# The opening of a two-layer graph kernel: scalar engine's order, order of the products of G, number of identity products

## The chip, the cores and the metric

The kernel runs on the eight cores of one Trainium2 chip, each core with one of the eight batch elements and a copy of the adjacency matrix and the weights. The cores do not exchange anything. The metric is the device time in microseconds (us) of the slowest core. A core has a matrix engine (PE in the profile; PEld is its weight load), a vector engine (DVE), a scalar engine (ACT), a general engine (POOL) and SP, which here only issues transfers.

## The reference, cut to what matters

```python
def _L0_gnn_ref(neuron_states, adjacency, Wq, Wk, Wv):        # x: (8, 1024, 256)
    q = jnp.einsum('bnd,ed->bne', neuron_states, Wq)
    k = jnp.einsum('bnd,ed->bne', neuron_states, Wk)
    v = jnp.einsum('bnd,ed->bne', neuron_states, Wv)
    rel = jnp.einsum('bnd,bmd->bnm', q, k)
    rel = adjacency.T[None, :, :] * rel
    rel = rel / jnp.linalg.norm(rel, axis=2, keepdims=True)
    return jnp.einsum('bnm,bmd->bnd', rel, v)

x = _layernorm(x + _L0_gnn_ref(x, adj, ...))
x = _layernorm(x + _L1_gnn_ref(x, adj, ...))      # 8 heads of masked softmax attention
```

The change touches only the beginning of layer 0. There the kernel does not form q and k: it forms A0 = Wq'Wk once ("the setup product"), then G = A0' xT, and then rel from G and xT.

## The kernel before, in words

All input arrives by transfers which SP issues in one fixed order: Wq and Wk of layer 0 (semaphore `w0_in`), pieces 0 and 1 of xT (`xT_in[p]`; a piece is 256 of the 1024 columns), then, once `w0_in` is complete, Wv of layer 0, piece 2, then piece 3 behind a wait for piece 0, then, behind a wait for piece 1, the three weights of layer 1, and the adjacency matrix in four parts of 1 MB, with x and the biases between its two column halves. SP does not wait for any compute engine in this stretch.

The layer 0 products are done in a split format: each operand is copied into a "high" half by ACT and the remainder, the "low" half, is formed by DVE (operand minus high half). A product then takes three passes: high x high, low x high, high x low. Index r stands for the half of A0, k for that of xT. A0, xT (per piece), Wv, G, v0 and rel all go through this pair of engines. Each engine runs its instructions strictly in the order in which the program writes them.

The order of the opening on each engine:

- PE: WARM = 8 products of the identity with itself (line 591, results unused), the setup product (four products with 256 columns, line 598, into the banks SUMS and SUMS + 1), `rewarm(6)` (six more identity products, line 605), `project_g(0)` (the first half of G, in two pieces of 256 columns with `rewarm(3)` between them, line 623), `values0` (v0 for all rows, line 640, in four pairs of row tiles), `rel_tiles(0)` (line 585), `project_g(1)` (line 623), `out_tiles(0)` (line 585), and so on. [...]
- ACT: the high half of A0 (line 907, behind `setup_pe`), xT pieces 0 and 1 (line 903), Wv (line 911), xT pieces 2 and 3, G, v0.
- DVE: the low half of A0 (line 1065, behind `setup_high`), of xT pieces 0 and 1 (line 1060), of Wv (line 1069), of pieces 2 and 3, G, v0 and the weights of layer 1; then, tile by tile, the mask on rel (line 1102, behind the adjacency transfer) and its low half (line 1052).

PSUM has a ring of six banks for these jobs in a list order (`JOBS`): a job may start when the one six places earlier has been emptied by DVE (`drained`). So tile 6 of rel waits for tile 0 to be emptied, and `project_g(1)` asks, ahead of its first product, for tiles 2 and 3 of rel to be emptied. Later stages (the second half of layer 0, then attention in 64 units of 128 rows and one head) follow in a fixed order on every engine.

Of the kernel before, what the change touches and what calls it, by code (L numbers as in the profile page):

```python
# [32 lines left out]
P = 128  # L33
C = D // P
# [11 lines left out]
EPS = 1e-5  # L46
QSCALE = -1.0 / float(np.sqrt(np.float32(HD)))
RING = 6
WARM = 8
REWARM = (6, 3)  # L50
SUMS, COLS = 6, 7
PV_BATCH = 2
LAST = GROUPS - 1
# [13 lines left out]
PAIRS = T // 2  # L67
# [68 lines left out]
def build(nc, x, xt, adj, wq0, wk0, wv0, wq1, bq1, wk1, bk1, wv1, bv1, wo1, bo1, out):  # L136
    with ExitStack() as ctx:
        def sb(name, shape, dt=F32):
            return ctx.enter_context(nc.sbuf_tensor(name, shape, dt))

        def sem(name):
            return ctx.enter_context(nc.semaphore(name))
# [3 lines left out]
        def overlay(size, *sets):  # L146

            found = []
            for one in sets:
                with ExitStack() as place:  # L150
                    for name, shape, dt in one:
                        found.append(place.enter_context(nc.sbuf_tensor(name, shape, dt)))
            sb(sets[0][0][0] + "_place", [P, size])
            return found
# [3 lines left out]
        A0 = sb("A0", [P, 2, C, D], F32R)  # L158
# [36 lines left out]


        pt, nr, rel, xT, v0l, k1, G, _, x1Tb = overlay(
            2 * HPG * T * GQ + NRING * N,
            [("pt", [P, 2, HPG, T, GQ], F32), ("nr", [P, NRING, N], F32)],
            [("rel", [P, 2, T, HALF], F32R),  # L200
             ("xT", [P, 2, C, N], F32R),
             ("v0l", [P, T, D], F32R),
             ("k1", [P, 2, N], F32),
             ("G", [P, 2, C, HALF], F32R)],

# [43 lines left out]
        setup_high = sem("setup_high")  # L249
        setup_low = sem("setup_low")  # L250
# [8 lines left out]
        xT_high = sem("xT_high")  # L259
        xT_low = sem("xT_low")  # L260
# [88 lines left out]
        def load_q(sp, g):  # L349

            _, hg, q0, _, _ = unit(g * UPG)
            for j in range(HPG):
                for r, src in enumerate((qhi, qhi, qlo)):
                    sp.dma_start(QS[r * HD:(r + 1) * HD, g % 2, j, :],
                                 src[j * HD:(j + 1) * HD, hg, q0:q0 + GQ]).then_inc(qs_in[g % 2][j], 16)

        def raw_home(name):

            _, h, w = name
            hg, q = divmod(w, 2)  # L360
            cols = slice(h * HALF, (h + 1) * HALF)
            t = T // 2 + 2 * (RAW.index(name) % 2)
            raw = xs[:, t:t + 2].rearrange("p t d -> p (t d)")
            return (raw, qhi[:, hg, cols], qlo[:, hg, cols]) if q else (raw, k1[:, 0, cols], k1[:, 1, cols])
# [199 lines left out]
        def _(pe):  # L564
            mm = nc.tensor.matmul
# [9 lines left out]
            def start_job(name):  # L575

                i = INDEX[name]
                if i >= RING and name not in LATE:
                    wait_drained(JOBS[i - RING])
                return PS[:, bank(name)]  # L580
# [8 lines left out]
            pe.wait_ge(consts, 6)  # L589
            for _ in range(WARM):  # L590
                mm(PS[:, SUMS, 0:P], ident[:], ident[:], start=True, stop=True)  # L591

            def setup():

                pe.wait_ge(w0_in, 16 * 2)
                for c in range(C):
                    for m in range(C):
                        last = mm(PS[:, SUMS + m, 0:D], w0[:, 0, c, m * P:(m + 1) * P], w0[:, 1, c, :],  # L598
                                  start=(c == 0), stop=(c == C - 1))
                last.then_inc(setup_pe, 1)  # L600

            def rewarm(times):

                for _ in range(times):
                    mm(PS[:, FIRST_BANK - 1, 0:P], ident[:], ident[:], start=True, stop=True)  # L605

            def project_g(h):

                pieces = PAIRS // 2 if h == 0 else 1
                width = HALF // pieces  # L610
                to = [start_job(("G", h, m)) for m in range(C)]
                for p in range(pieces):
                    if p:
                        rewarm(REWARM[1])
                    cols = slice(h * HALF + p * width, h * HALF + (p + 1) * width)
                    for k in range(2):
                        pe.wait_ge((xT_high, xT_low)[k], C * (p + 1) if h == 0 else C * PAIRS)
                        for c in range(C):
                            for m in range(C):
                                for r in range(2 - k):  # L620
                                    if h == p == k == c == m == 0:
                                        pe.wait_ge((setup_high, setup_low)[r], 1)
                                    last = mm(to[m][:, p * width:(p + 1) * width],  # L623
                                              A0[:, r, c, m * P:(m + 1) * P], xT[:, k, c, cols],
                                              start=(k == c == r == 0), stop=(k == 1 and c == C - 1))
                                if k == 1 and c == C - 1 and p == pieces - 1:
                                    last.then_inc(bank_filled, 1)

# [13 lines left out]
                last.then_inc(bank_filled, 1)  # L642

            setup()
            rewarm(REWARM[0])
            project_g(0)
            for p in range(T // 2):
                values0(p)
# [72 lines left out]

            rel_tiles(0, range(T))
            project_g(1)
            wait_drained(("v0", T // 2 - 1))
            out_tiles(0)
# [127 lines left out]
            for u in range(UNITS):  # L853
                g, r = divmod(u, UPG)
# [30 lines left out]
        def _(act):  # L885
# [12 lines left out]
            def high_xT(p):  # L898

                cols = slice(2 * p * P, 2 * (p + 1) * P)  # L900
                act.wait_ge(xT_in[p], 16)
                for c in range(C):
                    act.activation(xT[:, 0, c, cols], xTin[:, c, cols], ACT.Copy).then_inc(xT_high, 1)


            act.wait_ge(setup_pe, 1)
            act.activation(A0[:, 0], PS[:, SUMS:SUMS + C, 0:D], ACT.Copy).then_inc(setup_high, 1)
            high_xT(0)
            high_xT(1)
            act.wait_ge(wv0_in, 16)  # L910
            act.activation(wv0T[:, 0], w0[:, 2], ACT.Copy).then_inc(wv0_high, 1)
# [100 lines left out]
            for u in range(UNITS):  # L1012
                g, r = divmod(u, UPG)
# [316 lines left out]
```

## Time and profile before

| | |
|---|---|
| median of three runs | 230.27 us (230.13 to 230.34) |
| profiled execution, its own time | 230.38 us |
| span of its slowest core (core 2) | 228.3 us (the eight cores: 227.4 to 228.3) |
| time outside of that span | 2.1 us |
| PE / DVE / ACT / POOL busy | 97% / 76% / 69% / 34% of the span |
| chain that ended last, by engine | PE 92%, ACT 4%, DVE 2% |

The profile is of one execution. A row of the timeline gives the start, the duration from the first start to the last end, the engine, the line and how many instructions it merges. Start times are from the span's start of the core in question. Matrix products are pipelined: a row's duration is longer than the distance to the next one's start, and it is the distance that counts in a dense stretch.

### The profile page before, as it was taken

The page shows a single profiled execution, that of the slowest core. Times are in us where ns is not written, and L with a number is a line of the kernel's source. Part 1 is how long each engine was busy: PE and PEld are TensorE (multiplying, and loading weights), DVE is VectorE, ACT ScalarE, POOL GpSimd, SP SyncE. Part 2 cuts the span into 40 slices and gives each one's busy share as a digit, 9 for nine tenths or more (in the row PEclk, how much of TensorE's full clock was granted, in tenths as well). Part 3 has the DMA queues.
Part 4 walks back from the last instruction along what each step waited for, and adds up shares of the span by engine and source line. Part 5 has one row for each costly group of instructions (what it writes and reads, how often), then busy time and mean ns, then how long its engine had stood idle before and what let it go on. Part 6 is the DMA issues. An engine that isn't in the chain of part 4 may idle for free.

```text
span 228.3 us, 4775 instructions; the slowest of 8 cores (227.4 to 228.3 us)
## 1 busy us (share of the span) xinstructions
PE 220.8 (97%) x1820; PEld 172.8 (76%) x1820; DVE 173.6 (76%) x320; ACT 157.9 (69%) x279; POOL 77.4 (34%) x97
## 2 busy tenths in 40 slices
PE   7999999999999999999999999999999999999991
PEld 7898889988999888666666766767667677666780
DVE  0468980588716778999889899898998888986864
ACT  2465885067830518999989899889889887876600
POOL 8100681178513906034231121320310310570352
PEclk9999999999999999999999999999999999999998
DMA  5798991000044342871110010110110100010012
GB/s 163 152 287 277 309 252 38 0 1 0 6 104 102 71 115 46 185 169 49 31 46 14 23 47 3 35 37 0 47 26 6 49 17 3 0 46 3 3 46 93
DMA packets 14214, 16.56 MB, mean 73 GB/s; under 512 B 2928, under 2 KB 10608, under 8 KB 14192
## 3 DMA queue, kind: packets, MB, share of 16 engines
q1 hardware_dynamic: 14000, 16.00, 26.0%
q10 hardware_dynamic: 192, 0.26, 0.5%
q8 instruction: 14, 0.23, 0.4%
q14 instruction: 8, 0.07, 0.1%
HBM read 8.39 MB, written 1.05 MB: 41 GB/s over the span
## 4 chain that ended last, share of the span: by engine, by line
PE 92%; ACT 4%; DVE 2%; issue 0%; POOL 0%; POOLq 0%; DVEq 0%
PE PS L766 26%; PE PS L585 24%; PE PS L780 12%; PE PS L753 12%; PE PS L704 4%; PE PS L623 3%; ACT nr L994 3%; PE PS L640 2%; PE PS L800 2%; PE PS L591 2%; PE PS L598 1%; ACT pt L1026 1%; PE PS L605 1%; PE PS L687 1%; PE PS L665 1%; PE PS L810 1%
## 5 line engine op out<-in xcount | busy, mean ns | idle before, releaser
L1196 DVE CUSTOM_DVE_ANT_0 nr<-PS,negmask 128x1024 f32<-128x1024 f32 x64 | 78.0, 1218 | 4.3 <-PE PS L753 3.0
L994 ACT ACTIVATE nr<-nr,least 128x1024 f32<-128x1024 f32 x64 | 73.5, 1148 | 7.8 <-DVE least L1196 7.1
L766 PEld LDWEIGHTS PS<-ident,nr 128*128 128x128 f32 x512 | 55.0, 141 | 22.8 <-issue 11.9
L766 PE MATMUL PS<-ident,nr 128*128 128x128 f32 x512 | 70.7, 279 | 0.7 <-ACT pt L1026 0.5
L1281 DVE COPY pt<-PS 128x512 f32<-128x512 f32 x56 | 38.6, 689 | 10.7 <-PE PS L766 10.3
L1026 ACT ACTIVATE pt<-PS 128x512 f32<-128x512 f32 x64 | 38.0, 593 | 12.1 <-PE PS L766 11.2
L753 PE MATMUL PS<-KS,QS 128*128 128x512 f32 x128 | 45.2, 434 | 0.1
L518 POOL TENSOR_TENSOR rrow<-rowsum,minus 128x8 f32<-128x8 f32 (+1 forms) x8 | 12.5, 1562 | 58.9 <-ACT nr L994 58.9
L780 PE MATMUL PS<-pt,vs 128*32 128x256 f32 x448 | 30.2, 385 | 0.0
L585 PE MATMUL PS<-v0h,rel 128*128 128x256 f32 x128 | 23.8, 284 | 0.0
L780 PEld LDWEIGHTS PS<-pt,vs 128*32 128x32 f32 x448 | 11.6, 109 | 15.0 <-issue 10.0
L585 PE MATMUL PS<-G,xT 128*128 128x512 f32 x96 | 22.4, 391 | 0.0
L585 PEld LDWEIGHTS PS<-G,xT 128*128 128x128 f32 x96 | 17.8, 188 | 3.6
L933 ACT ACTIVATE rel<-PS 128x512 fp32r<-128x512 f32 x16 | 9.7, 604 | 15.6 <-DVE PS L1102 15.2
L585 PEld LDWEIGHTS PS<-v0h,rel 128*128 128x128 f32 x128 | 20.2, 191 | 0.1
L753 PEld LDWEIGHTS PS<-KS,QS 128*128 128x128 f32 x128 | 19.5, 191 | 0.4 <-issue 0.3
L585 PE MATMUL PS<-v0l,rel 128*128 128x256 f32 x64 | 18.1, 283 | 0.0
L469 POOL TENSOR_TENSOR QO<-QO,sq 128x512 f32<-128x512 f32 x12 | 15.5, 1295 | 3.1 <-ACT sq L937 1.7
L1052 DVE TENSOR_TENSOR rel<-PS,rel 128x512 fp32r<-128x512 f32 x16 | 11.0, 689 | 3.1 <-ACT sq L937 3.1
L994 ACT ACTIVATION_READ_ACCUMULATOR nr<-nr,least 128x1 f32 x64 | 12.4, 193 | 0.0
L585 PEld LDWEIGHTS PS<-v0l,rel 128*128 128x128 f32 x64 | 12.2, 191 | 0.1
L535 POOL CAST qlo<-QO 128x256 fp32r<-128x256 f32 x7 | 2.8, 400 | 24.0 <-DVE QO L1206 24.0
(114 smaller groups left out, 271.4 us busy)
## 6 DMA issues: line engine op xcount, KB each, us to landing
negmask<-in_adj SPq DMA_DIRECT2D x4, 1024.0 KB, 14.0
KS<-k SPq DMA_DIRECT2D x16, 128.0 KB
QS<-QO SPq DMA_DIRECT2D x48, 32.0 KB, 1.8
KS<-k SPq DMA_DIRECT2D x20, 64.0 KB, 2.0
xTin<-in_xT SPq DMA_DIRECT2D x4, 256.0 KB, 5.8
xs<-in_x SPq DMA_DIRECT2D x1, 1024.0 KB, 13.7
QS<-qlo SPq DMA_DIRECT2D x24, 32.0 KB, 1.9
out<-x SPq DMA_DIRECT2D x3, 256.0 KB, 2.2
```

The lines of the kernel that those rows point to most:

```text
L469: pool.tensor_tensor(sums, sq[:, (i - 1) % SQ] if m == 1 else sums, sq[:, i % SQ], ALU.add) \
L518: pool.tensor_tensor(rrow[:, cols], rowsum[:, units], minus[:, cols], ALU.pow).then_inc(rrow_ready, 1)
L585: last = mm(to, stationary(r), moving(k), start=first and n == 0, stop=final and n == 2)
L753: last = mm(PS[:, 2 * (u % 2) + h], QS[:, g % 2, j, qi * P:(qi + 1) * P].bitcast(F32R), (KS1 if hg else KS0)[:, j, h * HALF:(h + 1) * HALF ...
L766: last = nc.tensor.transpose(PS[:, 4 + k, i * P:(i + 1) * P], nr[:, u % NRING, t * P:(t + 1) * P], ident[:])
L780: last = mm(PS[j * HD:(j + 1) * HD, SUMS, 0:GQ], vs[:, t, h * HD:(h + 1) * HD], pt[:, g % 2, j, t, :], start=(t == 0), stop=(t == T - 1))
L933: act.activation(rel[:, 0, m, :], PS[:, bank(("rel", h, m))], ACT.Copy).then_inc(high, 1)
L994: act.activation(nr[:, u % NRING], nr[:, u % NRING], ACT.Exp, bias=least[:, u:u + 1], scale=-1.0, accum_out=rowsum[:, u:u + 1]).then_inc(p ...
L1026: act.activation(pt[:, g % 2, j, 0:TH, qi * P:(qi + 1) * P], PS[:, 4].rearrange("p (t q) -> p t q", q=P), ACT.Copy).then_inc(pt_a, 1)
L1052: v.tensor_tensor(dst, PS[:, bank(name)], hi.bitcast(F32), ALU.subtract) \
L1196: v.tensor_tensor_reduce(out=nr[:, u % NRING], in0=PS[:, k:k + 2].rearrange("p k n -> p (k n)"), in1=negmask[:, q0 // P + qi], scale=1.0, ...
L1281: v.tensor_copy(pt[:, g % 2, j, TH:T, qi * P:(qi + 1) * P], PS[:, 5].rearrange("p (t q) -> p t q", q=P)).then_inc(pt_b, 1)
```

## The change

ACT makes the high half of xT piece 0 before the high half of A0 rather than after it. `project_g` goes through its passes one operand pair at a time (all blocks of high A0 x high xT, then all of low A0 x high xT, then all of high A0 x low xT), with the wait for an operand ahead of its pass; the number of products and their sums are the same. There are 7 identity products in front of the setup product instead of 8, 2 instead of 6 behind it, and none between the two pieces of the first half of G, where there were 3.

```diff
-WARM = 8
-REWARM = (6, 3)
+WARM = 7
+REWARM = 2
...
                 for p in range(pieces):
-                    if p:
-                        rewarm(REWARM[1])
                     cols = slice(h * HALF + p * width, h * HALF + (p + 1) * width)
-                    for k in range(2):
-                        pe.wait_ge((xT_high, xT_low)[k], C * (p + 1) if h == 0 else C * PAIRS)
+                    for k, r in ((0, 0), (0, 1), (1, 0)):
+                        if r == 0:
+                            pe.wait_ge((xT_high, xT_low)[k], C * (p + 1) if h == 0 else C * PAIRS)
+                        if h == p == k == 0:
+                            pe.wait_ge((setup_high, setup_low)[r], 1)
                         for c in range(C):
                             for m in range(C):
-                                for r in range(2 - k):
-                                    if h == p == k == c == m == 0:
-                                        pe.wait_ge((setup_high, setup_low)[r], 1)
-                                    last = mm(to[m][:, p * width:(p + 1) * width],
-                                              A0[:, r, c, m * P:(m + 1) * P], xT[:, k, c, cols],
-                                              start=(k == c == r == 0), stop=(k == 1 and c == C - 1))
+                                last = mm(to[m][:, p * width:(p + 1) * width],
+                                          A0[:, r, c, m * P:(m + 1) * P], xT[:, k, c, cols],
+                                          start=(k == c == r == 0), stop=(k == 1 and c == C - 1))
...
             setup()
-            rewarm(REWARM[0])
+            rewarm(REWARM)
             project_g(0)
...
+            high_xT(0)
             act.wait_ge(setup_pe, 1)
             act.activation(A0[:, 0], PS[:, SUMS:SUMS + C, 0:D], ACT.Copy).then_inc(setup_high, 1)
-            high_xT(0)
             high_xT(1)
```

## Rows read from the trace of the kernel before

**Rows 1.** Span and mean granted clock of two of the eight cores.

```profile
core 2: 228.3 us, clock 0.995
...
core 4: 227.4 us, clock 0.993
```

**Rows 2.** Timeline of PE on core 2 to 24 us: start, duration, line, count.

```profile
1.52 3.79 PE L591 MATMUL PS<-ident 128*128 128x128 f32 x16 [1.52 <-POOL ident L453]
5.10 3.16 PE L598 MATMUL PS<-pt 128*128 128x256 f32 x8
8.10 1.50 PE L605 MATMUL PS<-ident 128*128 128x128 f32 x12
9.56 1.69 PE L623 MATMUL PS<-xT,A 128*128 128x256 f32 x12
11.08 0.83 PE L605 MATMUL PS<-ident 128*128 128x128 f32 x6
11.67 1.67 PE L623 MATMUL PS<-xT,A 128*128 128x256 f32 x12
13.17 5.82 PE L640 MATMUL PS<-wv0T,xT 128*128 128x256 f32 x48
18.83 5.39 PE L585 MATMUL PS<-G,xT 128*128 128x512 f32 x23
```

**Rows 3.** Timeline of ACT, DVE and SP's issues on core 2 to 16 us.

```profile
4.85 0.37 SPq L387 DMA_DIRECT2D pt<-in_L_gnn_Wv  x1
4.89 2.97 PEld L598 LDWEIGHTS PS<-pt 128*128 128x128 f32 x8
...
5.26 1.37 SPq L380 DMA_DIRECT2D xTin<-in_xT  x2
...
8.30 0.60 ACT L907 ACTIVATE A<-PS 128x512 fp32r<-128x512 f32 x1 [6.16 <-PE PS L598]
...
8.79 1.32 ACT L903 ACTIVATE xT<-xTin 128x256 fp32r<-128x256 f32 x4
8.93 0.69 DVE L1065 TENSOR_TENSOR A<-PS,A 128x512 fp32r<-128x512 f32 x1 [8.93 <-ACT A L907]
...
9.54 1.42 DVE L1060 TENSOR_TENSOR xT<-xTin,xT 128x256 fp32r<-128x256 f32 x4
...
10.87 0.69 DVE L1069 TENSOR_TENSOR wv0T<-pt,wv0T 128x512 fp32r<-128x512 f32 x1
```

**Rows 4.** Lines of PE to 16 us, core 2: duration ns min/median/max, first and last start.

```profile
L591 PE MATMUL PS<-ident x16: 421/421/580, 1.5 to 4.9; 128*128 128x128 f32 x16
...
L598 PE MATMUL PS<-pt x8: 379/634/634, 5.1 to 7.9; 128*128 128x256 f32 x8
...
L605 PE MATMUL PS<-ident x18: 271/275/275, 8.1 to 11.6; 128*128 128x128 f32 x18
```

**Rows 5.** Timeline of PE on core 4 to 24 us.

```profile
5.09 2.26 PE L598 MATMUL PS<-pt 128*128 128x256 f32 x8
...
17.91 6.30 PE L585 MATMUL PS<-G,xT 128*128 128x512 f32 x27
```

**Rows 6.** Timeline of DVE on core 2, then of SP, DVE and PE on core 3.

```profile
21.64 1.29 DVE L1102 TENSOR_TENSOR PS<-PS,negmask 128x512 f32<-128x512 f32 x2
...
5.06 2.33 SPq L380 DMA_DIRECT2D xTin<-in_xT  x2
...
22.12 1.30 DVE L1102 TENSOR_TENSOR PS<-PS,negmask 128x512 f32<-128x512 f32 x2 [0.50 <-DMA negmask<-in_adj]
...
27.63 0.68 DVE L1052 TENSOR_TENSOR rel<-PS,rel 128x512 fp32r<-128x512 f32 x1
...
28.73 2.96 PE L623 MATMUL PS<-xT,A 128*128 128x512 f32 x12
```

**Rows 7.** Stretches near the end, core 2: length, busy by engine, granted clock, DMA.

```profile
225.00:226.00 1.00, 0.00 (x0) 0.00 (x0) 0.29 (x2) 0.00 (x0) 0.65 (x2) 1.00 0.15 49
226.00:227.00 1.00, 0.00 (x0) 0.00 (x0) 0.17 (x1) 0.00 (x0) 0.00 (x0) 0.56 0.33 114
```

## Prediction, made before the changed kernel was run

> **What bounds the kernel now.** I read the spans of the cores first, then the timeline of PE over the opening, then ACT, DVE and SP over the same stretch, then the durations of PE's lines, and last the two places where a gain of the opening could be lost again.
>
> The chain that ended last is 92% PE, so an opening that PE finishes earlier is worth having if nothing else stands in its way. PE has no break from 1.52 us to the rel products at 18.83 us [rows 2], but not all of this is useful: 8.10 to 9.56 and 11.08 to 11.67 are identity products. Behind them stand real waits, which the filler hides. The products of G start at 9.56. The high half of A0 was there at 8.30 + 0.60 = 8.90, but ACT makes xT piece 0 only after it: four copies at 8.79 with 1.32 us in all, a pitch of about 0.31 and 0.41 for one, so the second of piece 0 ends at 8.79 + 0.31 + 0.41 = 9.51 [rows 3], and PE starts 0.05 later. So the order on ACT sets the start of G, and the three identity products between the pieces set that of its second piece.
>
> That earlier means shorter is seen by comparing two cores of the same execution. On core 4 the rel products start at 17.91, on core 2 at 18.83, 0.92 later [rows 2, 5]; the spans are 227.4 and 228.3, 0.9 apart [rows 1]. A shift of the whole opening passes through to the end one for one, at least to this size. The cause of that shift is the matrix clock. The granted-clock column shows full speed from the start, but the rows don't: the same identity product takes 421 ns early and 271 later, and the setup products 634 early and 379 late [rows 4]. That is the 1.2 GHz level, then 2.4. On core 2 it rises within the setup products, which take from 5.10 to 8.10; on core 4 they are over about 0.9 sooner, with all before them at equal times [rows 2, 5].
>
> **The change, part by part** (core 2, the slowest).
>
> *One identity product fewer in front.* Two of sixteen rows between 1.52 and 5.10 [rows 2], 0.224 us each: up to 0.45. But the setup product needs Wq and Wk, and SP, which waits for the same two, issues its next transfer at 4.85 [rows 3]. PE's first weight load of the setup product comes at 4.89 already [rows 3]. Hence it moves only to the arrival: 0.03, and the rest becomes a break of 0.37 us in PE's work. The bounds are 0 and 0.45; I take 0.03, since this row is the same semaphore.
>
> *ACT takes xT piece 0 first.* It has arrived before 6.63, when the issue that waits for it was already over [rows 3]. ACT has been idle for 6.16 us ahead of 8.30, so the 0.72 us of these two copies lie in idle time, done by 7.4, and the copy of A0 stays at 8.30. On core 3 the piece came later, before 5.06 + 2.33 = 7.39 [rows 6], so the copy of A0 can slip there by some tenths; that core has slack (its copy of A0 comes early because its clock rose early, as on core 4). The cost on core 2 is 0. The other pieces follow A0 at once: piece 1 ends where piece 0 ended before, 9.51, 0.6 earlier than now.
>
> *G by operand.* The pitch of a product of G is 1.50 / 12 = 0.125 (11.67 to 13.17, [rows 2]). Now step by step: high A0 at 8.90, PE starts the four high x high at 8.95, to 9.45. Low A0 comes from DVE at 8.93 + 0.69 = 9.62 [rows 3], so PE waits 0.22 and does the next four 9.67 to 10.17. Low xT piece 0 is DVE's next work: four at 9.54 in 1.42, a pitch of 0.33, so the second ends at 9.54 + 0.33 + 0.42 = 10.29; PE does the last four 10.34 to 10.84. DVE is now what sets the pace, and PE waits 0.5 for A0, 0.22 and 0.17. The new order of products removes a wait in the middle of a group: with the old order the second product would ask for low A0, and the first group would stand until 9.67; all eight would end at 10.67 instead of 10.17, so the new order is worth 0.5 of what follows.
>
> *No filler between the pieces.* Piece 1 has its high half at 9.51 and its low half at 9.54 + 1.42 = 10.96, while its first eight products last until 11.84. So twelve products without a wait: 10.84 to 12.34. Two identity products instead of six behind the setup product (0.43 instead of 1.3 us at full clock) only fill a wait: from 8.10 they end by 8.55, ahead of 8.95. If PE's clock were still low there they would take 0.9 and end at 9.0, which also costs next to nothing.
>
> *Sum.* v0 starts at 12.34 instead of 13.17: 0.83, with the 0.03 of the first part 0.86. v0 needs low Wv, which is there at 10.87 + 0.69 = 11.56 [rows 3]. It then runs 5.66 us without a wait as before, and rel starts at about 17.97. That is 230.38 - 0.86 = 229.5 for the profiled execution, and since that one was 0.1 above the median, 229.4 for the median.
>
> *What is late next.* The adjacency transfer doesn't move. On core 3 DVE had to wait for it: masking starts at 22.12. From there DVE empties tile 3 of rel at 27.63 + 0.68 = 28.31, 6.2 after the mask's start, and the second half of G, which needs that, started at 28.73, with 0.4 us to spare [rows 6]. So core 3 can gain only about 0.4 there. It would still be no later than core 2, for core 3 ran 1.0 ahead of it (second half of G at 28.73; on core 2, 18.83 + 10.9 = 29.73). On core 2 masking starts at 21.64 without such a wait: emptied by 27.85, against 29.73 - 0.86 = 28.87. Cover of 1.0 remains. The last term is the clock near the gaps: it is still full at 225 to 226, a whole microsecond without a product, and falls only in the next one [rows 7]. Breaks of 0.2 to 0.5 us with work between them don't look like enough to lower it.
>
> The Trainium skill ("TensorE: Matmul & The Clock Gate", "What's actually happening") says that the low clock is the default, that sustained activity releases it, and that the moment varies with the phase in which a run begins. The different ends of the setup product on cores 2 and 4 agree with that. By this rule a break just ahead of the rise speaks against the shorter warm-up; applied to the sum, it would take the gain away as rival B does.
>
> **Rivals.**
>
> A. *Forecast: the opening is 0.8 to 1.1 shorter on the slowest core, and this reaches the end.* 229.1 to 229.6; chance 0.76. The upper gain is for a core whose weights are there when the shorter warm-up ends: the setup product starts 0.45 earlier, but the rise stays where it is in time, so that what is saved behind it are the same products at twice the pace, 0.22: 0.83 + 0.22 = 1.05.
>
> B. *The rise of the clock comes late, since PE now stands still for 0.37 us before it.* Before, the rise on core 2 came at about 7.66: the eight rows of the setup product take 3.00 us from 5.10 [rows 2], which is six at the slow pitch of 0.43 and two at 0.22. PE's first work is at 1.52, 6.1 earlier. If the rise came as far behind the end of the break, at 5.07, it would be at 11.2. All setup products are then slow, ending at 8.3, A0 is copied to 9.1, and the products of G run at half speed, 0.25 each: 8.4 of them until 11.2, the other 15.6 by 0.125, end at 13.15. That is where v0 starts now: 230.3, no change. For it: nothing in the trace shows a rise after a break. Against it: the break is short beside the work around it, and [rows 7] shows that the clock tolerates gaps once high. Chance 0.12.
>
> C. *The same, but every later break counts too.* From the last one, at 10.34, the rise would come at 16.4. G then takes 24 x 0.25 = 6.0 from 9.1 to 15.1, five of v0's 48 products are slow until 16.4, 43 follow at 0.118: rel starts at 21.5 instead of 18.83, 2.7 later. 233.0. It decides against the change as soon as the rise comes later than 11.2 us on any one core, as the metric is the slowest. At low clock the breaks behind the setup product close by themselves (above, 9.0 against 9.1), which speaks against it. Chance 0.05.
>
> D. *A transfer takes over on the slowest core.* If the adjacency comes at 22.9 or later on a core with a late clock, the second half of G starts at 29.1 and more instead of 28.87, and the gain shrinks to 0.4 or 0.6: 229.7 to 229.9. The eight cores had it by 22.1 at the latest, and then on an early core. A late piece 0 of xT would do the same above 7.6 us. Chance 0.05; something that I don't see, 0.02.
>
> **How the numbers follow.** A change under 0.2% (0.46 us) can't be told from none here. A counts as faster, B as the same, C as slower; D is half and half. Faster 0.79, same 0.14, slower 0.07. Time: 229.4. Range: A with the scatter of single runs (0.1 either way) gives 229.0 to 229.7; with D and the near side of B it reaches 230.1.
>
> **What would show it.** In the changed kernel: the identity rows in front are fourteen; the setup product starts within 0.05 of where it did on cores where SP's issue comes at 4.85, and its slow and fast durations change over between 6 and 7.7 us; two xT copies on ACT at 6.2 to 7.5, ahead of A0's; v0 starts 4.0 us after A0's copy does instead of 4.87; DVE's masking has more waits for the adjacency; PE has no new wait ahead of the second half of G on the slowest core. Wrong would be: 634 ns rows or products of G at a pitch of 0.25 beyond 8 us (B or C), or a PE wait near 28 us on the slowest core (D).

## The result

The changed kernel takes 229.47 us (median of 22 executions, lowest 229.14) against 230.26 for the kernel before in the same comparison (22 executions). The ratio is 0.9968, 95% interval [0.9955, 0.9981]: faster by 0.32%, 0.8 us at the medians. The forecast was 229.4. Executions in which the cores of a die ran at a lower granted clock (one of these 22 and two of the kernel before) are left out of the ratio and of the counts below, as they are for the other kernels.

The spans of the cores in the profiled execution:

```profile
core 0: 227.5 us, clock 0.997
core 1: 225.9 us, clock 0.994
...
die 0 (median of its cores): 226.5 us, clock 0.995
die 1 (median of its cores): 227.0 us, clock 0.994
```

The slowest core went from 228.3 [rows 1] to 227.5. Core 1 is 1.6 us faster than core 0; before, the eight cores lay within 0.9. That wider spread is the second half of this story.

PE on core 0, the slowest, to 30 us (each identity product and each of the four setup products shows as two rows, as in x14 for 7 products):

```profile
1.52 3.35 PE L591 MATMUL PS<-ident 128*128 128x128 f32 x14 [1.52 <-POOL ident L453]
5.04 3.25 PE L598 MATMUL PS<-pt 128*128 128x256 f32 x8 [0.17 <-DMA pt<-in_L_gnn_Wk]
8.13 0.61 PE L605 MATMUL PS<-ident 128*128 128x128 f32 x4
9.07 3.47 PE L621 MATMUL PS<-xT,A 128*128 128x256 f32 x24 [0.33 <-ACT A L906]
12.38 5.76 PE L638 MATMUL PS<-wv0T,xT 128*128 128x256 f32 x48
17.98 11.07 PE L585 MATMUL PS<-G,xT 128*128 128x512 f32 x48
28.89 1.32 PE L621 MATMUL PS<-xT,A 128*128 128x512 f32 x5
```

Against [rows 2] the setup product starts 0.06 sooner (5.04), now behind a wait for its weights, v0 0.79 sooner (12.38 for 13.17) and rel 0.85 sooner (17.98 for 18.83). There is no wait ahead of the second half of G.

SP, ACT and DVE of the same core over the opening:

```profile
5.01 0.37 SPq L387 DMA_DIRECT2D pt<-in_L_gnn_Wv  x1
...
6.35 0.72 ACT L901 ACTIVATE xT<-xTin 128x256 fp32r<-128x256 f32 x2 [4.19 <-DMA xTin<-in_xT]
...
8.33 0.60 ACT L906 ACTIVATE A<-PS 128x512 fp32r<-128x512 f32 x1 [1.26 <-PE PS L598]
...
8.82 0.71 ACT L901 ACTIVATE xT<-xTin 128x256 fp32r<-128x256 f32 x2
8.96 0.69 DVE L1063 TENSOR_TENSOR A<-PS,A 128x512 fp32r<-128x512 f32 x1 [8.96 <-ACT A L906]
...
9.56 1.42 DVE L1058 TENSOR_TENSOR xT<-xTin,xT 128x256 fp32r<-128x256 f32 x4
```

ACT copies piece 0 at 6.35 in what was idle time, then waits 1.26 for the setup product. DVE does what it did in [rows 3], at the same distance behind ACT.

A measure serves for all that follows. The start of A0's copy on ACT depends on when the weights arrive and when the matrix clock rises. What comes after, up to v0, does not, unless a piece of xT or Wv comes late or the clock is still low when G starts; the few cores where that happened are named below. So I call the distance from the start of A0's copy to the start of v0 "the lead": 13.17 - 8.30 = 4.87 before, 12.38 - 8.33 = 4.05 after (4.01 to 4.05 on all eight cores). It shows to some hundredths what one edit does, where the time of the slowest of eight cores scatters by several tenths.

What is lost or won before the rel products stays so to the end. From the start of the rel products to the end of the span it is 209.4 to 209.9 us on every core of all the profiles below and of the kernel before, early and late cores alike. The scatter between cores is made in the opening.

### The profile page after: what moved, and what is told of

The parts are those of the page before. It is cut to its first block, busy times and chain, and to the rows that moved or that the text cites. A ratio compares the mean times of both kernels' runs of the same rounds, so it can differ in the third digit from the quotient of the medians.

```text
span 227.5 us, 4743 instructions; the slowest of 8 cores (225.9 to 227.5 us)
## 1 busy us (share of the span) xinstructions
PE 219.4 (96%) x1804; PEld 170.9 (75%) x1804; DVE 173.9 (76%) x320; ACT 157.8 (69%) x279; POOL 77.5 (34%) x97
## 3 DMA queue, kind: packets, MB, share of 16 engines
HBM read 8.39 MB, written 1.05 MB: 41 GB/s over the span
## 4 chain that ended last, share of the span: by engine, by line
PE 90%; ACT 4%; DVE 2%; DMA 2%; issue 0%; POOLq 0%; SPq 0%; POOL 0%; DVEq 0%
PE PS L764 26%; PE PS L585 24%; PE PS L778 12%; PE PS L751 12%; PE PS L702 4%; PE PS L621 3%; ACT nr L992 3%; PE PS L638 2%; PE PS L798 2%; DMA pt<-in_L_gnn_Wk 2%; PE PS L598 1%; ACT pt L1024 1%; PE PS L685 1%; PE PS L663 1%; PE PS L808 1%; DVE x L1140 1%
## 5 line engine op out<-in xcount | busy, mean ns | idle before, releaser
L1024 ACT ACTIVATE pt<-PS 128x512 f32<-128x512 f32 x64 | 38.0, 594 | 12.0 <-PE PS L764 11.2
```

The source lines that it names most:

```text
L1024: act.activation(pt[:, g % 2, j, 0:TH, qi * P:(qi + 1) * P], PS[:, 4].rearrange("p (t q) -> p t q", q=P), ACT.Copy).then_inc(pt_a, 1)
```

## The experiments

Each kernel was executed 11 or 12 times beside the kernel before on the same chip. They went in three sets of four on three different chips, the kernel before having there a median of 230.36 (first set), 230.38 (second) and 230.18 (third). Medians are compared within a set.

### First set: one part at a time

**ACT's order alone, in the kernel before.**

```diff
+            high_xT(0)
             act.wait_ge(setup_pe, 1)
             act.activation(A0[:, 0], PS[:, SUMS:SUMS + C, 0:D], ACT.Copy).then_inc(setup_high, 1)
-            high_xT(0)
             high_xT(1)
```

> The kernel before with one edit: ACT makes the high half of xT piece 0 ahead of that of A0. All identity products and the old product order stay. Theory (the parts only work together): the first product of G waits for the six identity products (12 rows from 8.10, ending near 9.4) instead of xT, then for low A0 near 9.67, so v0 starts 4.8 us after the start of A0's copy instead of 4.87; time within 0.1 of the kernel before. Rival (the ACT order alone was the bound): v0 starts some 4.3 after A0's copy and the time falls by 0.5.

Measured: 230.44, ratio 1.0003 [0.9978, 1.0028], lead 4.85 to 4.89. G starts 1.06 behind A0's copy instead of 1.26 on six of the eight cores (0.98 and 0.82 on the others), and all of it is lost again at v0. The order of ACT, which removes the most visible wait of the kernel before, is worth nothing by itself, since the filler and DVE come next.

**All but ACT's order.** The changed kernel with `high_xT(0)` behind A0's copy again.

```diff
-            high_xT(0)
             act.wait_ge(setup_pe, 1)
...
+            high_xT(0)
             high_xT(1)
```

> The changed kernel with ACT's old order (A0 before xT piece 0). Theory: G starts at 9.56 again, the eight products of the first two passes end at 10.56, low xT is there by 10.3, so G's two pieces run without a wait to 12.56: v0 starts 4.26 us after A0's copy starts (4.05 in the changed kernel), time 0.2 above the changed kernel, 0.6 below the kernel before. Rival (ACT's order is most of the gain): 4.65 or more, time 0.2 to 0.3 below the kernel before.

Measured: lead 4.19 to 4.21 on seven of the eight cores (4.61 on the other, whose Wv came late), so ACT's order is worth 0.17 beside the other parts. The time did not follow: 230.14, ratio 0.9982 [0.9958, 1.0006], with executions from 229.33 to 231.04. The profiled one is the latest of them (231.04): its core 7 has 229.0, the others 227.6 or less.

```profile
5.87 3.78 PE L598 MATMUL PS<-pt 128*128 128x256 f32 x8 [0.99 <-DMA pt<-in_L_gnn_Wk]
```

**Filler between the pieces.**

```diff
                 for p in range(pieces):
+                    if p:
+                        rewarm(3)
```

> The changed kernel with three identity products put back between the two pieces of G. Theory: nothing hides them, so v0 starts 4.05 + 0.6 = 4.65 us after A0's copy starts and the time is 0.2 to 0.25 below the kernel before. Rival (the filler lay in a wait that comes back without it): as the changed kernel, 0.8 below.

Measured: lead 4.69 to 4.72, as forecast, but the time is 230.99, ratio 1.0017 [0.9993, 1.0041]: 0.6 above the kernel before, where 0.2 below was expected. The lead is 0.17 better than before and the time is worse. So something outside the lead had become worse. Its profiled execution has a core that shows it (core 5, span 229.3; the other seven 227.1 to 228.1):

```profile
1.52 3.35 PE L591 MATMUL PS<-ident 128*128 128x128 f32 x14 [1.52 <-POOL ident L453]
5.66 3.75 PE L598 MATMUL PS<-pt 128*128 128x256 f32 x8 [0.79 <-DMA pt<-in_L_gnn_Wk]
...
10.19 2.04 PE L623 MATMUL PS<-xT,A 128*128 128x256 f32 x12 [0.33 <-ACT A L908]
```

The rows of the setup product on that core:

```profile
L598 PE MATMUL PS<-pt x8: 604/634/792, 5.7 to 8.8; 128*128 128x256 f32 x8
```

The weights came at 5.63 (SP's next issue). PE stood still for 0.79 us, and then all eight rows ran at the 1.2 GHz level (minimum 604 ns; 379 is a row at 2.4 GHz, as in [rows 4]). A0's copy starts at 9.45. On core 2 of the kernel before it started at 8.30. Core 7 of the run before this one shows the same: weights at 5.84, a break of 0.99, no fast row, A0's copy at 9.69.

**The old order of products.**

```diff
-                    for k, r in ((0, 0), (0, 1), (1, 0)):
+                    for k in range(2):
...
+                                for r in range(2 - k):
```

> The changed kernel with the old order of products in G (for each block high A0, then low A0). Theory: the first product runs at 8.95, the second waits for low A0 until 9.67, then 23 products at 0.125 without a wait: v0 starts 4.25 us after A0's copy, time 0.2 above the changed kernel. Rival (the order is worth the 0.5 by which the first eight products end sooner): 4.55, time 0.5 above the changed kernel.

Measured: lead 4.17 to 4.21, so the order of products is worth 0.16; the rival's 4.55 is out. Time 230.16, ratio 0.9986 [0.9963, 1.0009]: a cluster from 229.67 to 229.79, where the theory has it, and six of eleven executions at 230.1 to 231.2.

After this set the question was no longer what the lead is made of but where the tail came from. All kernels of it but the first have 7 identity products in front.

### Second set: the tail, and what sets the lead

**The changed kernel again**, without an edit.

> The changed kernel once more, as the reference for the others of this set. v0 starts 4.03 us after A0's copy. The last set of kernels, all with 7 identity products in front, had many executions 0.5 to 1.4 us above their lowest cluster. Theory (the tail belongs to the shorter warm-up: a core whose Wq and Wk land late stands still, and its clock rises later): here too, on this chip, a third of the executions or more lie above 229.9. Rival (the tail came from those edits or from chance): at most one in ten, as in the kernel before.

Measured: 230.00, ratio 0.9991 [0.9976, 1.0007], executions from 229.53 to 231.34, seven of twelve above 229.9. The tail is the changed kernel's own. On this chip its gain is 0.4 at the median and can't be told from none by the ratio.

**Eight identity products in front.**

```diff
-WARM = 7
+WARM = 8
```

> The changed kernel with the eighth identity product put back in front. Theory: the typical core loses up to 0.2, since its setup product starts up to 0.4 later at low clock, but the late cores don't, so the lowest cluster is 0 to 0.1 higher than the changed kernel's and the tail is thin as in the kernel before: median 229.5, no worse than the changed kernel on the same chip. Rival (the product fewer is a gain): median 0.15 to 0.2 higher than the changed kernel.

Measured: 229.70, ratio 0.9974 [0.9959, 0.9988], executions from 229.52 to 230.14. The lowest is that of the changed kernel (229.52 and 229.53) and the tail is gone. The lead is 4.01 to 4.05, with 4.37 on one core whose Wv came late.

**DVE makes low xT piece 0 first**, with 8 in front.

```diff
-WARM = 7
+WARM = 8
...
-                    for k, r in ((0, 0), (0, 1), (1, 0)):
+                    for k, r in ((0, 0), (1, 0), (0, 1)):
...
+            low_xT(0)
             dve.wait_ge(setup_high, 1)
             v.tensor_tensor(A0[:, 1], PS[:, SUMS:SUMS + C, 0:D], A0[:, 0].bitcast(F32), ALU.subtract).then_inc(setup_low, 1)
-            low_xT(0)
```

> As the kernel with 8 identity products and the changed rest, and DVE makes the low half of xT piece 0 ahead of that of A0 (both its inputs are there while DVE idles), with high A0 x low xT as the second pass of G and low A0 as the third. Theory (DVE sets the pace behind A0's copy): PE runs eight products from 0.72 behind A0's copy without a wait, low A0 is there in time, and all 24 take 3.0: v0 starts 3.65 us after A0's copy instead of 4.03, time 0.35 to 0.4 less than with the old DVE order. Rival (something else bounds the pieces): 4.03 and no gain.

Measured: lead 3.64 to 3.67, as forecast. The 24 products of G now run without a wait; its core 3:

```profile
7.37 0.76 DVE L1058 TENSOR_TENSOR xT<-xTin,xT 128x256 fp32r<-128x256 f32 x2 [7.37 <-ACT xT L901]
7.55 0.58 ACT L906 ACTIVATE A<-PS 128x512 fp32r<-128x512 f32 x1
...
8.16 0.69 DVE L1064 TENSOR_TENSOR A<-PS,A 128x512 fp32r<-128x512 f32 x1
...
8.27 3.08 PE L621 MATMUL PS<-xT,A 128*128 128x256 f32 x24 [0.73 <-ACT A L906]
```

Time 229.50, ratio 0.9969 [0.9951, 0.9987], lowest 228.94 where the changed kernel's is 229.53: 0.5 below it at the median, 0.2 below the kernel with 8 and the changed rest. Two of twelve executions are late (230.4 and 231.41). Core 4 of the profiled one shows one way for that to happen:

```profile
4.94 1.89 PE L598 MATMUL PS<-pt 128*128 128x256 f32 x8
5.00 3.09 SPq L380 DMA_DIRECT2D xTin<-in_xT  x2
...
7.72 0.72 ACT L901 ACTIVATE xT<-xTin 128x256 fp32r<-128x256 f32 x2 [5.59 <-DMA xTin<-in_xT]
...
8.35 0.58 ACT L906 ACTIVATE A<-PS 128x512 fp32r<-128x512 f32 x1
```

All of the setup product was done by 6.83, but ACT stood waiting for piece 0 of xT until 7.72, with A0's copy queued behind it. This is the price of the new order on ACT: it makes A0's copy, and not only G, depend on a transfer. The copy could have started near 6.9, when the product was done; at 8.35 the core is one of the two slowest of this execution (227.2).

**Six identity products behind the setup product.**

```diff
-REWARM = 2
+REWARM = 6
```

> The changed kernel with 6 identity products behind the setup product instead of 2. Theory (DVE sets the pace there, so the filler is nearly hidden): G starts 1.1 us after A0's copy instead of 0.74, but v0 starts only 0.05 to 0.1 later than 4.03 behind it; time as the changed kernel. Rival (filler costs what it takes): v0 0.36 later, time 0.35 above.

Measured: G starts 1.05 or 1.06 behind A0's copy on six cores, and the lead is still 4.04 or 4.05 there. The filler of four products is hidden, for DVE sets the pace. The time, 230.74, ratio 1.0020 [0.9999, 1.0042], misses both expectations. It has 7 in front, and half of its executions are in the tail. Core 0 of its profile, span 228.7, where the other seven have 226.2 to 227.5:

```profile
5.43 3.78 PE L598 MATMUL PS<-pt 128*128 128x256 f32 x8 [0.56 <-DMA pt<-in_L_gnn_Wk]
...
9.01 1.85 PE L605 MATMUL PS<-ident 128*128 128x128 f32 x12
...
9.25 0.60 ACT L906 ACTIVATE A<-PS 128x512 fp32r<-128x512 f32 x1 [1.48 <-PE PS L598]
```

The same picture again: weights at 5.40, a break of 0.56, the setup product takes 3.82 to A0's copy, and part of the filler is slow too, so that it now costs 0.24 of lead (4.28).

### Third set: the break, more and less

**Four identity products in front.**

```diff
-WARM = 7
+WARM = 4
```

> The changed kernel with 4 identity products in front instead of 7. PE's first work ends near 3.6 us, the weights land at 4.2 to 5.7, so every core has a break of 0.6 to 2 us. Theory (a break ahead of the setup product delays the rise of the clock): on most cores all eight rows of the setup product are at 634 ns, A0's copy starts 3.8 us after the weights, near 8.7 on the typical core and beyond 9.3 on the slowest, median 230.8 or more. Rival (the rise goes by the time since PE's first work or is chance): setup rows mixed as in the changed kernel, median 229.5 to 230.0.

Measured: six of the eight cores have all eight rows at the low level, on the other two one or two rows reach the high level. Core 0, PE and then its setup product:

```profile
1.52 2.08 PE L591 MATMUL PS<-ident 128*128 128x128 f32 x8 [1.52 <-POOL ident L453]
4.84 3.78 PE L598 MATMUL PS<-pt 128*128 128x256 f32 x8 [1.25 <-DMA pt<-in_L_gnn_Wk]
8.42 1.06 PE L605 MATMUL PS<-ident 128*128 128x128 f32 x4
9.40 3.46 PE L621 MATMUL PS<-xT,A 128*128 128x256 f32 x24
```

```profile
L598 PE MATMUL PS<-pt x8: 631/631/792, 4.8 to 8.0; 128*128 128x256 f32 x8
```

With a break ahead of it the setup product takes 3.82 from its start to A0's copy on five of these six cores (4.08 on core 7, where piece 0 of xT was late too), and 3.45 and 3.56 on the other two; in the kernel before, which had no break, it took 2.2 to 3.2. All profiles together show the mechanism: no setup row was fast on nine cores, and each of them had stood still for 0.56 to 1.74 us just before. On all cores without a wait for the weights of 0.48 or more, at least one row was fast. The rival, that the rise goes by the time since PE's first work, is out: that work began at 1.52 in both kernels. In the kernel before the setup rows were fast by 7.9 on every core; here five cores still ran slow identity rows behind the setup product, to 8.4 us and later. The size was forecast wrong: 230.29, ratio 1.0005 [0.9995, 1.0015], against 230.8 or more. By the time G starts, at 9.40, the clock is up (24 products in 3.30, a lead of 4.04), so there the loss ends with the setup product. On core 2 it goes on into G: G starts at 8.78, its first six or so products are still slow, and the lead is 4.37. On the other seven cores the lead is 4.03 to 4.07. At the median the four products taken away cost 0.7 against the kernel with 8 and the changed rest on this chip (229.59, below), which is the whole gain and no more.

**Seven identity products in front, in the kernel before.**

```diff
-WARM = 8
+WARM = 7
```

> The kernel before with one edit: 7 identity products in front instead of 8. v0 starts 4.87 us after A0's copy as before. Theory: the lowest executions are 0.1 or less under those of the kernel before, and a third or more lie over 230.8, where the kernel before has one in ten: median 230.4 to 230.8. Rival (one product fewer is harmless or a gain): median 230.1 to 230.3 and a thin tail.

Measured: 230.21, ratio 1.0010 [0.9996, 1.0025], lead 4.86 to 4.89 on seven cores. Three of eleven executions are above 230.8 (230.89, 230.97, 231.75); the highest of 35 of the kernel before on this chip was 230.78. That is less than the third that was expected, and median and tail both lie where the rival had them. In this kernel the product fewer isn't shown to do harm. This execution's slowest core (229.0) has another cause, and shows that not every late core is one of the clock: piece 0 of xT came near 9.4, and G started at 10.25 where A0's copy had been at 7.04. On its cores 1 and 3 the weights came late as well (breaks of 0.57 and 0.48), and the setup rows were fast almost at once.

```profile
9.47 1.44 ACT L903 ACTIVATE xT<-xTin 128x256 fp32r<-128x256 f32 x4 [1.84 <-DMA xTin<-in_xT]
```

**No identity product behind the setup product**, 8 in front.

```diff
-WARM = 7
-REWARM = 2
+WARM = 8
+REWARM = 0
```

> The changed kernel with 8 identity products in front and none behind the setup product. PE then stands still from the setup product's end to the high half of A0, 0.75 us. Theory (a short break behind the rise costs nothing; filler there is hidden): as with 8 and 2, median 229.7, v0 4.03 behind A0's copy. Rival (the two products keep the clock up): products of G at half speed on some cores, v0 more than 4.2 behind A0's copy there, median above 230.

Measured: 229.59, ratio 0.9978 [0.9959, 0.9998], lead 4.03 or 4.04 on all eight cores. The break of 0.75 us behind the rise costs nothing.

**Nine in front, low xT first.** The kernel of the second set with `WARM = 9`.

> The kernel with DVE's low half of xT piece 0 first, with 9 identity products in front instead of 8. Theory: the setup product starts at 5.3 instead of 5.1, which costs 0.1 to 0.2 where the clock rises late and nothing where the weights land late; in return fewer cores have a break, so the tail is thinner: lowest execution 229.1, median 229.5, none above 230.5. Rival (8 was enough, the rest is transfer times): median 0.1 to 0.2 higher than with 8, with the same tail.

Measured: 229.32, ratio 0.9967 [0.9952, 0.9982], lowest 228.70, ten of eleven executions at 229.62 or below, one at 230.94. A twelfth took 232.67, because one core had 230.6 where the others had 227.3 or less; ratio and counts leave it out. So the expectation of none above 230.5 failed, and nine products do not end the tail. Lead 3.65 to 3.67. No core of the profiled execution waits for its weights (they came at 4.16 to 5.09, the setup product starts at 5.5). It is 0.9 below the kernel before at the median, the most of all kernels here. The one with 8 in front had 0.88 on its chip, so that 8 and 9 can't be told apart.

### The tail, counted

Call an execution late when it is more than 1.0 us above the lowest of its kernel in its set. With 7 identity products in front: 3 of 21 (the changed kernel's first comparison), 3 of 12 (again), 4 of 11, 6 of 12, 4 of 11, 6 of 12 and 3 of 11: 29 of 90. With 8 or 9: 1 of 11, 0 of 11, 2 of 12, 1 of 11, 1 of 11, and the kernel before 2 of 35, 3 of 34 and 1 of 35: 11 of 160. The execution at 232.67 would make it 12 of 161.

These groups differ in more than the products in front, so compare like with like. In the changed kernel and its variants it is 26 of 79 with 7 and 4 of 45 with 8 or 9, which is hardly chance. The strictest pair, where nothing else differs and the chip is the same, is 3 of 12 against 0 of 11, which can be chance; so can 3 of 11 against 1 of 35 for the kernel before. That the tail belongs to the product taken away in front is therefore likely and not shown by a single edit.

Of the late executions with 7 in front four have a profile. In three (the kernel with ACT's old order, the one with filler between the pieces and the one with six products behind) the slowest core waited for its weights and then ran the whole setup product at the low level. In the fourth, the kernel before with 7, a piece of xT was late. So late weights with the clock still low are the greater part of what was seen, and the share in the other late executions is open.

## Why the prediction was right, and where not

**What bounds the opening, and that a shift passes through:** right. Rel starts 0.85 sooner on the slowest core, its span is 0.8 shorter, and the distance from rel to the end is the same on every core of every profile (209.4 to 209.9).

**The sum of the parts behind A0's copy:** right to a hundredth on core 0. Forecast were 12.34 - 8.30 = 4.04, measured 4.05, though PE begins G 0.74 behind A0's copy, not 0.65. DVE sets the pace, so PE's later start is absorbed, and with DVE's order changed the lead fell to 3.65. That also explains the filler behind the setup product, which the forecast had as nearly free (measured: none, 2 or 6 products, the same lead).

**The parts are not additive.** Put back or taken alone in the leads: ACT's order 0.17, order of products 0.16, filler between the pieces 0.67, and ACT's order by itself in the kernel before 0.00. The forecast gave a joint sum, which holds.

**"The new order is worth 0.5 of what follows":** wrong. It compared the ends of the first eight products, 10.67 and 10.17, but the next four wait for low xT in either case. By the prediction's own steps that leaves 0.33. It also let all eight products of the old order run behind the wait, though the first needs only the high halves and is done before it. Measured 0.16. It didn't enter the sum, since this went step by step.

**One identity product fewer in front, taken at 0.03 with a break of 0.37 behind it:** wrong, and it hidden in the total by luck. The forecast had the setup product start 0.22 behind the weights' arrival (5.07 for 4.85); it starts 0.03 behind it. In the profile after, core 7 has its weights about as late as core 2 had before, and starts 0.17 sooner than 5.10, not 0.03:

```profile
4.90 0.37 SPq L387 DMA_DIRECT2D pt<-in_L_gnn_Wv  x1
...
4.93 1.99 PE L598 MATMUL PS<-pt 128*128 128x256 f32 x8
```

PE's work in front ends where the setup product starts on cores with early weights, at 4.67, or up to 0.2 later by the idle time that the profile gives. So for weights at 4.85 the break would have been 0.21 at most. That the slowest core started 0.06 sooner is because its weights came at 5.01. Its A0 copy then started 0.03 later than on core 2 before (8.33), and v0 took 0.06 less to rel than there (5.60 for 5.66). These small terms of both signs happen to add up to 0.85, where the forecast had 0.86.

The sign that the setup rows change from slow to fast between 6 and 7.7 us failed too: on cores 1, 2, 5 and 7 the median row took 379 ns, so that most rows were fast, from 5 to 6 us on.

The larger error is in how the term was weighed: as a break on one core with one time of arrival, while the weights arrive anew in each execution on eight cores, of which the last counts. SP's issue behind them comes at 4.1 to 5.8 in the profiles of all these kernels. The range of this term should have been taken from that scatter.

**The size at the median:** 229.47 against 229.4 forecast, but in part by luck of the comparison. The same kernel on a second chip had 230.00, above the 229.0 to 229.7 that the forecast gave for A, with a gain of 0.4 that can't be told from none.

**Rival B** (the clock rises late) had the right mechanism and the wrong price. It put the rise at 11.2 and the result at 230.3, no change. In the profiles with 7 in front the clock is up soon after the setup product, so that G runs at full pace, but the late rise goes together with late weights, which B did not count: A0's copy at 9.25, 9.45 and 9.69 instead of 8.30. With the gain of 0.8 this leaves such an execution slower than the kernel before. As an outcome of the median B didn't come true in the first comparison, with 3 late executions of 21. On the chip of the second set the median lay 0.5 above the lowest. Rival C is refuted by the kernel with 4, where G is at full pace within its first few products on seven cores and from its seventh or so on the eighth, in spite of the breaks. Breaks behind the rise change nothing (also in the kernel with no filler there). The Trainium skill ("TensorE: Matmul & The Clock Gate", "What's actually happening") has the low clock as the default which activity releases; the kernel with 4, at 631 ns for the rows behind its break, agrees.

**Rival D:** "DVE's masking has more waits for the adjacency" was wrong. In the profile after, no core's DVE waited for it. A late piece 0 of xT was named in D from 7.6 us on. In the profiles of the eleven runs with ACT's new order its copy starts at 5.31 to 7.90, on 6 of 88 cores above 7.6; on core 4 above it cost 1.4 us. So this does take part in the tail, but it is common to kernels with 7 and with 8 products in front.

## What to carry to other kernels

When several producers feed one consumer, removing the wait that the profile shows may give nothing (here 0.00) until the next two producers are moved as well; write down the arrival of every operand after the change and take the last. Work that only fills time can protect against a late input: four products fewer in front cost 0.7 at the median. Judge its removal by the spread over cores and executions, and not by one core's profile. And where the total scatters, look for a distance between two rows that only the edit can move: the lead told 0.16 us apart where the total could not.

## What the runs showed of the hardware

The rise of the matrix clock comes at other times on the eight cores of one execution, and it can come later when PE pauses before it. With 4 products in front all eight cores paused for 0.62 to 1.74 us, and on six of them all eight rows of the setup product ran at the low level. With 7 or 8 in front seven cores of the profiles paused for 0.48 or longer: three then had only slow rows (after 0.56, 0.79 and 0.99), and four had rows at the high level almost at once (after 0.48, 0.57, 0.69 and 0.85). So the length of the pause alone does not decide. On core 5 of the changed kernel the weights came at 5.70, and PE had waited 0.85 us:

```profile
5.72 1.99 PE L598 MATMUL PS<-pt 128*128 128x256 f32 x8 [0.85 <-DMA pt<-in_L_gnn_Wk]
...
8.50 3.45 PE L621 MATMUL PS<-xT,A 128*128 128x256 f32 x24 [0.34 <-ACT A L906]
```

In the kernel with 8 and the changed rest, where the pause was 0.69, a last identity row of 274 ns shows that the clock was up before it; on the other three the identity rows were all slow. What decides there is open. Once up, the clock stayed so over a break of 0.75 us. The granted-clock column of the profile shows full speed (1.00) over the first 12 us of the cores with slow and with fast rows that were looked at; only the durations of equal rows (631 and 379 ns) tell the level.
